# Rotary attention of a twelve-sublayer decoder: three-pass rounded projections, weights split one sublayer earlier, another order of pieces and units

### What is the reference?

```python
x = x + _L1_attn_ref(_layernorm(x), ...)              # power attention
x = x + _L1_xattn_ref(_layernorm(x), ctx_2048, ...)   # rotary attention

def _L1_xattn_ref(x, h_ctx_kv, wq, wk, wv, wo, wk_ctx, wv_ctx, q_norm_w, k_norm_w):
    q = (x @ wq).reshape(B, L, 16, 128)        # L = 128 tokens, x has 256 features
    k = (x @ wk).reshape(B, L, 4, 128)
    v = (x @ wv).reshape(B, L, 4, 128)
    q = rms_norm(q, q_norm_w); k = rms_norm(k, k_norm_w)
    k_ctx = rms_norm((h_ctx_kv @ wk_ctx).reshape(B, T, 4, 128), k_norm_w)
    v_ctx = (h_ctx_kv @ wv_ctx).reshape(B, T, 4, 128)
    q = q * cos + rotate_half(q) * sin
    k = k * cos + rotate_half(k) * sin
    ...                                         # [k_ctx, k] and [v_ctx, v], 4 heads of q share one
    scores = jnp.einsum('blhd,bmhd->bhlm', q, k_full) * scale + mask
    probs = jax.nn.softmax(scores, axis=-1)
    out = jnp.einsum('bhlm,bmhd->blhd', probs, v_full)
    return out.reshape(B, L, 2048) @ wo
```

### Which lines change?

The projections of the rotary attention take rounded inputs: x and weights are each split into a high and a low part, and a piece is high*high + high*low + low*high. The split of the first four kinds of weights (kc, vc, k, q0) and the context's turning and split are done during the power attention, in memory that it does not use; the other four kinds are split within the rotary attention. Pieces come kind by kind for both sequences, ten of them first and the last six every second step; units alternate between the sequences in pairs. The rope copy moves from VectorE to ScalarE, and the reciprocal from GpSimd (a power) to VectorE. The clock-keeping products at this sublayer's start go. The next sublayer's weights are loaded after the sixth piece instead of at once.

```diff
@@ power_attention
+    ahead = core.rotary = RotaryInputs(core)
 (gpsimd)
+            if step >= 7 and step - 7 < 2 * ahead.EARLY:
+                ahead.rest(pool, step - 7)
 (tensor)
+            if step == HQ:
+                ahead.turn_context(pe)
 (scalar)
+            if step >= 6 and step - 6 < 2 * ahead.EARLY:
+                if step == 6:
+                    act.wait_ge(core.weights_loaded["L1x"], 16)
+                    act.wait_ge(qk_low_done, 3)
+                ahead.round(act, step - 6)
+        ahead.round_context(act)
 (vector)
+            if step == HQ + 1:
+                ahead.rest_context(dve)
+class RotaryInputs:
+    KINDS = ("kc", "vc", "k", "q0", "v", "q1", "q2", "q3")
+    EARLY = 4
+    def round(self, act, n):
+        j, k = divmod(n, KD)
+        self.nc.scalar.activation(exact(self.high[j][:, k, :]), self.weights[j][:, k, :], ACT.Copy).then_inc(self.rounded, 1)
+    def rest(self, pool, n):
+        j, k = divmod(n, KD)
+        pool.wait_ge(self.rounded, n + 1)
+        self.nc.gpsimd.tensor_tensor(exact(self.low[j][:, k, :]), self.weights[j][:, k, :], self.high[j][:, k, :],
+                                     ALU.subtract).then_inc(self.split, 1)
...
@@ rotary_cross_attention
-    KINDS = ["k", "kc", "q0", "v", "vc", "q1", "q2", "q3"]
-    LEAD, LAG_T, LAG_O, LAG_Y, LAG_X = 8, 2, 3, 4, 3
+    KINDS = inputs.KINDS
+    LEAD, LAG_X, LAG_T, LAG_O, LAG_Y = 9, 3, 2, 3, 4
+    PIECE_AT = [*range(10), 10, 12, 14, 16, 18, 20]
+    NORM_AT = 3
+    unit = lambda u: (u // 2 % 2, u // 4 * 2 + u % 2)
+    ROUND_AT = {2: 10, 4: 11, 7: 12, 9: 13, 11: 14, 13: 15}
+    REST_AT = {1: (10, 11), 9: (12,), 11: (13,), 13: (14,), 15: (15,)}
+    n_vector, n_gpsimd, n_tensor, n_scalar = normalise(core, s, before_low=context_parts, banks=(4, 5), warm=False)
 (sync)
+        sp.wait_ge(piece_made, 6)
         core.load(sp, "L1f")
 (gpsimd)
+        inputs.rest(pool, 8)
+        inputs.rest(pool, 9)
+            if step > LEAD:
+                u = step - LEAD - 1
+                pool.wait_ge(total_inv, u + 1)
+                nc.gpsimd.tensor_tensor(p2, p2, ..., ALU.mult).then_inc(p_done, 1)
...
-                pool.wait_ge(exp_done, u + 1)
-                nc.gpsimd.tensor_tensor(total[:, u % 2, :], total[:, u % 2, :], minus_one, ALU.pow).then_inc(total_inv, 1)
+            for m in REST_AT.get(step, ()):
+                inputs.rest(pool, m)
 (tensor)
                 for k in range(KD):
-                    last = nc.tensor.matmul(p_bank[n % 2][:, :], src[:, k, i * P:(i + 1) * P], rhs[:, k, :],
-                                            start=(k == 0), stop=(k == KD - 1))
+                    nc.tensor.matmul(out, xh[:, k, tokens], high[:, k, :], start=(k == 0), stop=False)
+                pe.wait_ge(inputs.split, KD * (j + 1))
+                for k in range(KD):
+                    nc.tensor.matmul(out, xh[:, k, tokens], low[:, k, :], start=False, stop=False)
+                if kind[-1] != "c":
+                    pe.wait_ge(s["features_done"], i + 1)
+                for k in range(KD):
+                    last = nc.tensor.matmul(out, xl[:, k, tokens], high[:, k, :], start=False, stop=(k == KD - 1))
                 last.then_inc(piece_made, 1)
...
 (scalar)
+            if step - LAG_X in ROPE_STEPS:
+                act.wait_ge(rope_turned, r + 1)
+                nc.scalar.copy(out, heads(x_bank[:, :])).then_inc(rope_done, 1)
...
+            if step in ROUND_AT:
+                inputs.round(act, ROUND_AT[step])
 (vector)
-                nc.vector.tensor_copy(out, heads(x_bank[:, :])).then_inc(rope_done, 1)
+            if step > LEAD:
+                u = step - LEAD - 1
+                dve.wait_ge(exp_done, u + 1)
+                nc.vector.reciprocal(total[:, u % 2, :], total[:, u % 2, :]).then_inc(total_inv, 1)
...
-            if step == LEAD + 8 + LAG_Y:
-                add_to_x(0)
-        add_to_x(1)
+        for i in range(B):
+            add_to_x(i)
```

More of the change, by code:

```diff
@@ L70, in __init__ @@
         self.const = self.sb("const_sb", [P, dram["const"].shape[1]])
+        self.rotary_early = self.rounded("rotary_early", *ROTARY_EARLY)
+        self.rotary_keys = self.rounded("rotary_keys", *ROTARY_KEYS)
         self.arena = self.sb("arena", [P, ARENA])
@@ L90, in sb, with rounded @@
         return (ctx or self.ctx).enter_context(self.nc.sbuf_tensor(name, shape, dt))
+    def rounded(self, name, at, size):
+        with self.nc.sbuf_tensor(f"{name}_offset", [P, at], F32), self.nc.sbuf_tensor(name, [P, size], F32) as tile:
+            return tile
     def sem(self, name):
@@ L165 @@
 EXACT_SIZE = 12352
+ROTARY_EARLY = (4704, 6144)
+ROTARY_KEYS = (22000, 2048)
 HEAD_PAIRS = 8
@@ L187, in normalise @@
         s["stats_done"], s["mv_done"], s["rstd_done"], s["xn_done"], s["turned"], s["features_done"])
-    turned_bank = [core.bank[b][:, 0:D].rearrange("p (k t) -> p k t", k=KD) for b in range(B)]
+    turned_bank = [core.bank[b][:, 0:D].rearrange("p (k t) -> p k t", k=KD) for b in banks]
     of_sequence = lambda a, b: a[:, :, b * P:(b + 1) * P]
@@ L222, in tensor @@
         pe.wait_ge(core.const_loaded, 16)
-        keep_clock(core)
+        if warm:
+            keep_clock(core)
         for b in range(B):
@@ L1555, in _, with __init__, turn_context @@
                 rest_of_head(step - 2)
-def context_features(core, pe, act, made, done, banks):
-    nc = core.nc
-    if pe is not None:
+            if step == HQ + 1:
[3 more added lines that the diff above has]
+    EARLY = 4
+    SLOT = 2 * KD * 512
+    def __init__(self, core):
+        self.core, self.nc = core, core.nc
+        w = core.weights("L1x")
+        by_row = lambda a: a.rearrange("p (k n) -> p k n", k=KD)
+        self.weights = [by_row(w["q"])[:, :, 512 * int(n[1]):512 * int(n[1]) + 512] if n[0] == "q" else by_row(w[n])
+                        for n in self.KINDS]
+        late = core.carver(core.exact_parts, KD * 2 * N, EXACT_SIZE)
+        slots = [core.rotary_early[:, 0:self.SLOT], core.rotary_early[:, self.SLOT:2 * self.SLOT], core.rotary_keys[:, :],
+                 core.rotary_early[:, 2 * self.SLOT:3 * self.SLOT]] + [late(self.SLOT) for _ in self.KINDS[self.EARLY:]]
+        self.high = [by_row(a[:, 0:KD * 512]) for a in slots]
+        self.low = [by_row(a[:, KD * 512:2 * KD * 512]) for a in slots]
+        context = core.carver(core.exact_parts, EXACT_SIZE - KD * 2 * N, EXACT_SIZE)
+        self.ch, self.cl = context(KD, N), context(KD, N)
+        self.bank = core.bank[0][:, :]
+        names = ("rounded", "split", "context_turned", "context_copied", "context_high", "context_done")
+        self.rounded, self.split, self.turned, self.copied, self.ch_done, self.cl_done = (
+            core.sem(f"rotary_{n}") for n in names)
+    def round(self, act, n):
[6 more added lines that the diff above has]
+                                     ALU.subtract).then_inc(self.split, 1)
+    def turn_context(self, pe):
+        core = self.core
@@ L1562, in context_features @@
         pe.wait_ge(core.const_rest_loaded, 16)
         pe.wait_ge(core.ctx_loaded, 16)
[L1564 to L1577, removed]
+        for k in range(KD):
+            for b in range(B):
+                last = self.nc.tensor.transpose(self.bank[:, k * N + b * P:k * N + (b + 1) * P],
+                                                core.ctx_sb[:, b, k * P:(k + 1) * P], core.ident)
@@ L1627, in rotary_cross_attention, with factor_of, rope_parts, context_parts @@
         sem("p_turned"), sem("pT_done"), sem("o_made"), sem("oT_done"), sem("y_made"))
-    n_vector, n_gpsimd, n_tensor, n_scalar = normalise(core, s)
     heads = lambda a: a.rearrange("p (h d) -> p h d", h=4)
     over = lambda a: a.unsqueeze(1).to_broadcast([P, 4, a.shape[1]])
+    def factor_of(kind, i):
+        col = {"k": 0, "kc": 4}.get(kind, 8 + 4 * int(kind[1]) if kind[0] == "q" else 0)
+        return sums[:, i, col:col + 4]
+    def rope_parts(dve, r):
+        n = ROPES[r]
+        i, kind = n % B, KINDS[n // B]
+        into = factor_of(kind, i)
+        cw, sw = tables[kind[0]]
+        dve.wait_ge(raw_done, r + 1)
+        if r >= 2:
+            dve.wait_ge(roped, r - 1)
+        part, src = heads(cos_part[:, r % 2, :]), heads(raw[:, r % 2, :])
+        if kind == "kc":
+            last = nc.vector.tensor_tensor(part, src, over(w["kn"]), ALU.mult)
+        else:
+            nc.vector.tensor_tensor(part, src, over(cw), ALU.mult)
+            part = heads(sin_part[:, r % 2, :])
+            nc.vector.tensor_tensor(part[:, :, 0:64], src[:, :, 64:128], over(sw[:, 0:64]), ALU.mult)
+            last = nc.vector.tensor_tensor(part[:, :, 64:128], src[:, :, 0:64], over(sw[:, 64:128]), ALU.mult)
+        last.then_inc(parts_done, 1)
+        dve.wait_ge(square_done, r + 1)
+        nc.vector.tensor_reduce(into, heads(square), AX, ALU.add).then_inc(reduced, 1)
+        dve.wait_ge(reduced, r + 1)
+        if kind[0] == "k":
```

(96 more changed lines are left out.)

88 lines of the change are left out of this document (32 added, 56 removed).

### What does the profiler show before the change?

How to read it: one execution, slowest core, us unless ns; L and a number is a source line. 1 busy time by engine, 2 the same in 40 slices (tenths; PEclk the granted TensorE clock), 3 DMA queues, 4 the chain that set the end, 5 groups by cost and what they waited for, 6 DMA issues and landing times. The chain is left out here.

```text
span 660.4 us, 10586 instructions; the slowest of 8 cores (639.8 to 660.4 us)
## 1 busy us (share of the span) xinstructions
PE 570.6 (86%) x3708; PEld 470.3 (71%) x3708; DVE 395.6 (60%) x1049; ACT 330.3 (50%) x729; POOL 264.5 (40%) x238
## 2 busy tenths in 40 slices
PE   4999976987897899979899997989678866778997
PEld 4999954554896799944478887954346545658997
DVE  2677767996555466767736214238897353365554
ACT  5877626985663655433455544211235323136663
POOL 2555522010683444126846425204242212017884
PEclk8999978999799899998688886778889977888999
DMA  8960029000913700060000009230000069020000
GB/s 242 332 230 1 2 67 323 11 1 1 323 69 128 262 1 1 2 224 0 2 1 0 1 1 316 106 109 0 1 0 1 1 226 354 20 87 1 2 1 17
DMA packets 4068, 57.33 MB, mean 87 GB/s; under 512 B 560, under 2 KB 816, under 8 KB 1840
## 3 DMA queue, kind: packets, MB, share of 16 engines
q1 hardware_dynamic: 4016, 56.66, 25.6%
HBM read 56.40 MB, written 0.26 MB: 86 GB/s over the span
## 5 line engine op out<-in xcount | busy, mean ns | idle before, releaser
L1043 POOL TENSOR_TENSOR exact_parts<-arena,exact_parts 128x768 fp32r<-128x768 f32 (+1 forms) x43 | 76.3, 1779 | 28.3 <-PE bank L1103 13.3
L219 POOL TENSOR_TENSOR arena<-arena 128x1 f32<-128x1 f32 x24 | 12.8, 551 | 104.7 <-DVE arena L201 104.7
L1062 PE MATMUL bank<-exact_parts 128*128 128x256 f32 x164 | 45.4, 297 | 2.0 <-ACT exact_parts L1135 2.0
L1063 PE MATMUL bank<-exact_parts 128*128 128x256 f32 x164 | 44.6, 292 | 0.0
L1135 ACT ACTIVATE exact_parts<-arena 128x768 fp32r<-128x768 f32 (+1 forms) x43 | 35.2, 819 | 10.2 <-DVE x_tokens L848 5.7
L178 PE MATMUL bank<-const_sb 128*128 128x128 f32 x176 | 29.1, 334 | 12.7 <-PEq L2769 5.3
L178 PEld LDWEIGHTS bank<-const_sb 128*128 128x128 f32 x176 | 26.8, 240 | 16.4 <-DMA const_sb<-in_const 4.2
L1068 PE MATMUL bank<-exact_parts 128*128 128x256 f32 x164 | 34.8, 298 | 1.0 <-POOL exact_parts L1043 0.8
L1062 PEld LDWEIGHTS bank<-exact_parts 128*128 128x128 f32 x164 | 33.2, 202 | 2.4 <-ACT exact_parts L1135 2.4
L1063 PEld LDWEIGHTS bank<-exact_parts 128*128 128x128 f32 x164 | 33.2, 203 | 0.0
L1147 ACT ACTIVATE exact_parts<-bank 128x256 fp32r<-128x256 f32 x43 | 16.5, 384 | 31.5 <-DVE bank L1196 30.0
(11 more groups left out here) (380 smaller groups left out, 1867.9 us busy)
## 6 DMA issues: line engine op xcount, KB each, us to landing
arena<-in_w_L3f SPq DMA_DIRECT2D x1, 9616.0 KB, 33.2
arena<-in_w_L0a SPq DMA_DIRECT2D x7, 1280.0 KB, 22.7
arena<-in_w_L2a SPq DMA_DIRECT2D x1, 6800.0 KB, 23.3
arena<-in_w_L1a SPq DMA_DIRECT2D x1, 6280.0 KB, 23.5
arena<-in_w_L1x SPq DMA_DIRECT2D x1, 6272.0 KB, 22.4
arena<-in_w_L0f SPq DMA_DIRECT2D x1, 6088.0 KB, 23.5
arena<-in_w_L1f SPq DMA_DIRECT2D x1, 3608.0 KB, 13.6
arena<-in_w_L3sel SPq DMA_DIRECT2D x1, 1408.0 KB, 6.8
```

What stands on the lines that cost most here:

```text
L1043: nc.gpsimd.tensor_tensor(exact(wl[:, i % LOW_SLOTS, :]), chunk_w[:, c, :], wh[:, i % SLOTS, :], ALU.subtract).then_inc(wl_done, 1)
L1062: nc.tensor.matmul(banks[n], high[:, n * KD + k, :], xh[:, k, :], start=(k == 0), stop=False)
L1063: nc.tensor.matmul(banks[n], high[:, n * KD + k, :], xl[:, k, :], start=False, stop=False)
```

### What were the times without the change?

| what | value |
|---|---|
| time, median of 3 runs (each) | 659.14 us (654.51, 659.14, 687.35) |
| the profiled execution: its own time / span of its slowest core (5) | 662.24 us / 660.4 us |
| spans of the eight cores | 639.8 to 660.4 us |
| TensorE busy, slowest core | 570.6 us (86%) |
| VectorE / ScalarE / GpSimd busy, slowest core | 60% / 50% / 40% |
| core 2, window 180 to 266 us (power attention): TensorE / ScalarE / GpSimd busy | 78.05 / 48.18 / 42.80 us of 86 |
| core 2, rotary attention: transposes of the context begin / first piece / last rows of unit work shown | 282.72 / 286.26 / 377.27 us |
| core 2, GpSimd power 128x4 / addition 128x512 in the ropes, mean | 1.124 / 1.277 us |

### What was predicted before the run?

TensorE was taken to set the rotary attention's pace once units run, GpSimd the first scores. Terms -5.8 - 2 - 2 + 5.4 + 1 gave -3.4 us, about -5 with the clock: 653 us predicted, range 646 to 661.

### Faster or slower?

Slower: a run takes 0.56% more time than it did.

The changed kernel took 661.02 us (median of 20 runs, 657.41 to 690.59) and the kernel before 658.25 us (20 runs): ratio 1.0056, 95% interval 1.0033 to 1.0079. It is slower by half a per cent; the forecast was 653 us in a range of 646 to 661. Ratios leave out the slow runs, in most of which the cores of one die were granted a lower clock; medians in us take in all runs. The profiled execution took 659.5 us, its cores 645.4 to 657.7.

The account below looks back on a forecast made before the run.

Parts of the forecast that it names:

- eight roundings more in the power attention, and ScalarE's fuller stage: Power attention: eight more roundings and a fuller ScalarE stage were to cost about 1 us.
- The case against the forecast: ScalarE late for every unit of twelve piece steps, 1 us each; power attention 3 us longer; 668 us, no own chance.
- Pieces in three passes: Rotary attention, TensorE: six 128x512 products make a piece about 1.44 us instead of 1.80; sixteen pieces save 5.8 us.
- First scores 2 us earlier: Rotary attention's start: TensorE multiplies from about 282.7 instead of 286.26 us, GpSimd sets the first scores, 2 us gained.
- Six waits of 0.9 us behind the turns of q1 to q3: Rotary attention: TensorE waits for ScalarE's 0.59 us copy plus hand-over in six turns, about 0.9 us each, 5 us.
- -5.8 - 2 + 5.4: Rotary attention: pieces save 5.8 us, probabilities' wait 2; turn waits cost 5, a second sequence's late residual addition 0.4.
- The wait of 3.18 us for the first scaled probabilities: Rotary attention: this wait was to shorten by about 2 us, since the reciprocal leaves GpSimd.
- -5.8 - 2 - 2 + 5.4: Rotary attention: savings of 5.8 (pieces), 2 (first scores) and 2 us (probabilities' wait), against 5 (turns) and 0.4 (residual addition).
- a little less for the clock: Less time at a reduced clock behind the removed wait, taking the sum from -3.4 to about -5 us.

### Why was the prediction wrong?

**The main cause.** The kernel is slower because the weight roundings that moved into the power attention were put ahead of instructions that others wait for. In steps 6 and 10 one of them delays the Square by 0.52 us. VectorE's product of 128x256 then starts inside GpSimd's subtraction instead of ahead of it and takes 1.32 us instead of 0.59. A second rounding delays the copy of kT by 0.52 us, and TensorE stops for 2.03 us instead of 0.27, twice. Behind the first stop its clock is at the lower of its two levels (1.2 GHz) for 3.4 us on most cores, behind the second on some; with the same stops filled by 1.6 us of products whose result is not used the clock fell on no core and the stage took 82.0 us. The power attention took 83.7 to 84.8 us instead of 76.83. With the changed power attention alone, and the rotary attention of before, the kernel was slower by 1.04% (6.8 us). With the same roundings moved to where ScalarE was idle anyway, the power attention took 78.84 instead of 83.68 us on the same chip, and the kernel's ratio to the one before fell from 1.0033 (1.0012 to 1.0054) to 0.9983 (0.9965 to 1.0001).

**The step that failed.** The prediction put "eight roundings more in the power attention, and ScalarE's fuller stage" at about 1 us. It measured 6.8 to 8.0 us for the power attention. The prediction names no row for this term. Ahead of it stood busy times of 48.18 us for ScalarE in a window of 86, a window that begins 26 us too early; within the power attention itself it was 40.32 of 76.83 us. By any such share eight copies of 0.52 us fit, and they do fit, but not at the place in the order where they stand. The case against the forecast had named a stretch of 3 us, less than half of what came. The parts, from the traces of the changed kernel and of before: two stops longer by 1.76 us each, 3.5 us; 1.6 us for each fall of the clock behind them (3.4 us at half speed); 1.2 us in the last steps (14.4 instead of 13.2 us from the last product of the log sums on), where the context's transposes and two roundings were added; that last part was not tried by itself. With one fall that is 6.3 of 6.9 us; the other 0.6 us lie in the steps behind the stops and stay open. GpSimd had a smaller fault of the same kind: one of its new subtractions stands ahead of the spreading of the logarithms, and this kept TensorE waiting for 1.09 us instead of 0.27 once ScalarE's roundings had been moved.

**Pieces in three passes: right.** Forecast 1.44 us instead of 1.80; measured 1.40.

**First scores 2 us earlier: wrong.** They came 27.6 us after the sublayer's start in the changed kernel and 25.5 us with the old rotary attention, on one chip, so 2.1 us later. TensorE does start at once, but after a stop and, on many cores, at the lower clock (2.7 us for a piece). GpSimd sets the pace, as forecast, and has more to do than before: five ropes instead of four are turned ahead of the first scores, with four subtractions between them. In the changed kernel's core 0 it works from 303.65 us to the first scores with no gap over 0.2 us; with the old rotary attention it stood idle for 4.08 us there.

**Six waits of 0.9 us behind the turns of q1 to q3: right in sum.** On core 4 five of them measured 0.67 to 0.73 us and the first 1.31 us, 4.8 us together where 5 were forecast. A wait behind a turn of q0, of 1.8 to 1.9 us on most cores, was not in the forecast.

**The stretch behind the first scores: far better than forecast.** From the first scores to the end it went from 76.4 to 71.2 us, 5.2 us less, where the terms for it gave about 2.4 (-5.8 - 2 + 5.4). The wait of 3.18 us for the first scaled probabilities is gone (the second such turn waits 0.82 us), and six pieces at 1.4 us lie behind the first scores instead of seven at 1.8. How much each gives was not tried by itself.

**The sum.** Forecast: -4.4 us in the rotary attention (-5.8 - 2 - 2 + 5.4), +1 for the roundings, and a little less for the clock. Measured: -3.2 us in the rotary attention, and +6.9 in the power attention (against the kernel before on other chips). That the change's own sublayer came out near its forecast is luck in part: its start was 4 us worse than forecast and the rest 3 us better. The neighbour that took its work decided.

**The chip.** Where cores of the kernel before were granted 0.81 of the clock in the rotary attention (two of eight in its first trace, six of eight on one other chip), that stage took 110 to 112 us instead of 100 to 102. The changed kernel was granted 0.81 there in none of its three traces, and on that other chip it was faster by 1%. On a chip where the kernel before took 651.08 us it was slower by 0.33%. The forecast had left this level out. The Trainium skill, "TensorE: Matmul & The Clock Gate", section "Seeing it yourself", describes a limit on current that takes a whole die to 13/16 of the clock once three of its cores run dense matmuls. The recorded value is 0.8125, which is 13/16; but in the first trace of the kernel before only cores 4 and 5 of their die were held at it in this stage, and cores 6 and 7 were not. It is tempting to say that rounded passes are spared, and nothing here shows it: in the first trace of the changed kernel core 4 was held at 0.8125 for 27.5 us in the first sublayer while it ran mostly rounded products, and no run changed the kind of product alone. Why the changed rotary attention escaped stays open.

### What carries over to other kernels?

Work moved into a neighbour's idle time has a place, not only a size: on an in-order engine, put it just before the instruction that waits anyway (here the copy of the head output, ahead of which ScalarE was idle for 0.6 to 1.3 us in each step concerned), not between a result and the one who waits for it. Do this for every engine that gets a share of the work, here GpSimd too. Check by the timeline whether a delay of half a microsecond moves a VectorE instruction with two SBUF inputs into a GpSimd one: here 0.52 us became 1.25. Price a change on one chip against its own base, since the same kernel took 651 us on one chip and 665 on another, where long stretches ran at 0.81 of the clock.

### What did the runs show of the hardware?

A VectorE product of two SBUF tensors (128x256) took 0.42 us alone, 0.59 us when it started 0.27 us ahead of a GpSimd subtraction of 128x512, and 1.31 to 1.33 us when it started about 0.27 us behind one of 1.28 to 1.30 us, in every trace where it did so. In the four traces with stops of 2.03 us TensorE's clock was at the lower level behind the first one in 24 of 32 cores, behind the second in 7 of 32; behind stops of 1.65, 1.50, 1.14 or 1.09 us in none of 8 cores each; and with the wait filled by 1.6 us of products in none of 8. A fall cost 1.6 us. A third granted level of 0.81 held for most of a sublayer of about 110 us, on some chips and cores only, in the rotary attention of the kernel before and in none of three traces in that of the changed kernel; for shorter stretches it also came in other sublayers of both kernels, with rounded and with float32 products. GpSimd's power of 128x4 elements took 1.12 us on average, as long as its product of 128x512 elements (1.05 us).
